# The order of VectorE's normalisation and its minimum of transposed maxima in a windowed attention step

### Which function is being tuned?

```
xn = layernorm(x)
scores = einsum('bhsd,bhswd->bhsw', q, kw) / hd ** 0.5    # kw: the last 64 keys of each query
attn = softmax(where(valid, scores, -inf))
s = einsum('bhsw,bhswd->bhsd', attn, vw) ... @ Wo.T
g = silu(ffn(xn))                                         # gate, top 4 of 16 experts, shared expert
out = x + s * g
```

### Which lines change?

VectorE issues `normalise(m, p)` (L1012) directly behind `value_sum(m, p)` (L1005) and ahead of `minus_max(j, k)` (L989). The waits of each instruction stay as they are: `normalise` waits for the sum and the reciprocal, `minus_max` for TensorE's transposition of the maxima.

```diff
                 if rows:
                     denominator(m, p)
                     value_sum(m, p)
+                if rows:
+                    normalise(m, p)
                 if not tail:
                     minus_max(j, k)
-                if rows:
-                    normalise(m, p)
```

### What did one profiled run look like?

How to read it: one execution, slowest core, us unless ns; L and a number is a source line. 1 busy time by engine, 2 the same in 40 slices (tenths; PEclk the granted TensorE clock), 3 DMA queues, 4 the chain that set the end, 5 groups by cost and what they waited for, 6 DMA issues and landing times.

```text
span 429.5 us, 15378 instructions
## 1 busy us (share of the span) xinstructions
PE 395.0 (92%) x5438; PEld 317.1 (74%) x5503; DVE 331.6 (77%) x865; ACT 296.1 (69%) x622; POOL 309.1 (72%) x287
## 2 busy tenths in 40 slices
PE   6788999999979999999989898899999999999996
PEld 5566677777757777667757687788888888888873
DVE  6798667568895655546555699799999999999993
ACT  3724565655536666575755689689998989898993
POOL 4206988745537979999556688588888888888883
PEclk9999999999998999999999999899999999999999
DMA  8830222200002455355996366648484939393700
GB/s 207 221 72 0 73 78 80 74 1 2 1 0 83 140 161 157 122 179 171 226 256 207 68 120 121 113 107 157 101 162 94 164 82 172 85 174 82 133 13 19
DMA packets 57312, 48.08 MB, mean 112 GB/s; under 512 B 14400, under 2 KB 53696, under 8 KB 55744
## 3 DMA queue, kind: packets, MB, share of 16 engines
q1 hardware_dynamic: 57280, 47.68, 46.9%
HBM read 24.85 MB, written 22.81 MB: 111 GB/s over the span
## 4 chain that ended last, share of the span: by engine, by line
PE 69%; POOL 10%; DVE 7%; issue 5%; ACT 4%; DMA 2%; SPq 1%; POOLq 1%; ACTq 0%; DVEq 0%
PE bank L1253 11%; PE bank L1239 9%; PE bank L1066 9%; PE bank L1068 9%; PE bank L1067 9%; POOL h_lo L509 4%; PE bank L1237 4%; PE bank L1271 3%; PE bank L1272 3%; PE bank L1282 2%; PE bank L1173 2%; PE bank L1246 2%; PE bank L1085 2%; POOL head_row L453 2%; DMA q_scr<-qk_part 2%
## 5 line engine op out<-in xcount | busy, mean ns | idle before, releaser
L509 POOL TENSOR_TENSOR h_lo<-hid,h_hi 128x512 fp32r<-128x512 f32 x72 | 93.2, 1297 | 63.2 <-ACT h_hi L662 42.9
L982 DVE TRANSPOSE_TENSOR_REDUCE mx<-bank 128x16 f32<-128x512 f32 x128 | 84.2, 696 | 4.7 <-PE bank L1239 2.3
L545 POOL TENSOR_TENSOR work<-sil,work 128x512 f16<-128x512 f32 x64 | 72.9, 1160 | 18.6 <-ACT work L699 13.9
L545 POOL TENSOR_TENSOR work<-hid,work 128x512 f16<-128x512 f32 x64 | 73.0, 1162 | 17.6 <-ACT work L699 10.7
L938 DVE TENSOR_TENSOR sil<-sil,bank 128x512 f32<-128x512 f32 x64 | 43.9, 686 | 47.7 <-PE bank L1068 39.8
L657 ACT ACTIVATE sil<-bank 128x512 f32<-128x512 f32 x72 | 43.0, 597 | 51.9 <-PE bank L1068 51.4
L1253 PE MATMUL bank<-nm_f,head_row 128*128 128x32 bf16 x2048 | 61.0, 176 | 0.0
L1253 PEld LDWEIGHTS bank<-nm_f,head_row 128*128 128x128 bf16 x2048 | 56.0, 96 | 0.5
L662 ACT CAST h_hi<-hid 128x512 fp32r<-128x512 f32 x72 | 44.2, 613 | 10.5 <-DVE hid L941 8.5
L941 DVE TENSOR_TENSOR hid<-sil,bank 128x512 f32<-128x512 f32 x64 | 44.0, 687 | 4.0 <-PE bank L1173 1.8
L692 ACT ACTIVATE hid<-bank 128x512 f32<-128x512 f32 x64 | 34.7, 595 | 9.4 <-PE bank L1253 7.8
(11 more groups left out here) (215 smaller groups left out, 1021.2 us busy)
## 6 DMA issues: line engine op xcount, KB each, us to landing
v_win<-v_scr SPq DMA_DIRECT2D x16, 400.0 KB, 3.2
q_stack<-q_scr SPq DMA_DIRECT2D x16, 384.0 KB, 7.4
k_stack<-k_scr SPq DMA_DIRECT2D x8, 480.0 KB, 5.9
shared<-k_scr SPq DMA_DIRECT2D x8, 480.0 KB, 5.9
v_scr<-v_tok SPq DMA_DIRECT2D x8, 400.0 KB, 2.5
q_scr<-qk_part SPq DMA_DIRECT2D x16, 192.0 KB, 2.1
x_all<-in_L_attn_x SPq DMA_DIRECT2D x8, 256.0 KB, 3.4
q_scr<-qk_part SPq DMA_DIRECT2D x16, 128.0 KB, 2.0
```

What stands on the lines that cost most here:

```text
L509: nc.gpsimd.tensor_tensor(h_lo[h][:, :], hid[h][:, :], h_hi[h][:, :].bitcast(f32), ALU.subtract).then_inc(hlo_ok, 1)
L545: nc.gpsimd.tensor_tensor(p_lo[k], prob[k][:, :], p_hi[k], ALU.subtract).then_inc(plo_ok, 1)
L982: nc.vector.tensor_reduce(mx[k % 2][:, h * 2 * POS:(h + 1) * 2 * POS], ps_s[(k * HALVES + h) % SBANKS][:, :].rearrange("p (n q) -> p n q", ...
```

### How long did it take before?

| what | value |
|---|---|
| profiled execution, its own time | 431.26 us |
| its span | 429.5 us |
| TensorE busy over the span | 395.0 us (92%) |
| VectorE busy over the span | 331.6 us (77%) |
| ScalarE busy over the span | 296.1 us (69%) |
| GpSimd busy over the span | 309.1 us (72%) |
| TensorE busy from 320 to 360 us | 38.08 of 40 us |
| VectorE busy from 320 to 360 us | 38.67 of 40 us |
| ScalarE busy from 320 to 360 us | 36.53 of 40 us |
| GpSimd busy from 320 to 360 us | 33.31 of 40 us |
| the instructions that swap, L989 and L1012 | 265 ns each on average |

### What did the forecast say?

The prediction took VectorE as the limit in the attention steps: 7.3 us of stalls less some 1 to 2 us at late maxima, net about 6 us, so 432.8 + 6.0 = 438.8 us, with a range of 435.8 to 441.5.

### Did it help?

The kernel now needs 1.1% more time.

| what | before | changed |
|---|---|---|
| median of all runs, us | 433.62 (6 runs, 432.0 to 434.62) | 438.6 (6 runs, 437.2 to 441.9) |
| ratio to before, 95% interval | | 1.011 (1.0082 to 1.0138) |
| span of the profiled execution, us | 429.5 | 435.5 |
| VectorE busy, us | 331.6 | 337.3 |
| TensorE busy, us | 395.0 | 398.7 |

The change makes the kernel slower by 1.1%, or 4.8 us (3.6 to 6.0 by the interval). The number of instructions of every engine is the same; VectorE's busy time grows by 5.7 us.

A forecast was written before the change was run, and what follows sets the result against it.

The forecast's parts named there:

- VectorE sets the pace of the attention steps: Attention steps: VectorE takes 2.72 us per step, its instructions back to back with no wait for another engine in between.
- the prediction's rival: TensorE and ScalarE pace with VectorE, stall falls into slack, five short waits go: 430.3 us; over 0.5% faster had chance 0.05.
- the stall of the normalisation behind the sum it reads: VectorE, each step: normalisation starts 0.53 us behind the sum's start, against 0.41 for the minimum; 0.12 us, 61 steps, 7.3 us.
- The later minimum does no harm: Minimum comes some 0.3 us later, but the step-ending subtraction moves only by the stall; TensorE has other work before using it.
- The 1 to 2 us that late maxima would give back: About one step per batch, 7 batches: normalisation fills the wait, the 0.12 us stall vanishes, up to 0.2 us more saved.
- the five short waits: VectorE's waits for transposed maxima besides the 2.5 us one: about half a microsecond each, 2.5 us in all.

### Why was the prediction right?

**VectorE sets the pace of the attention steps: right.** In the settled steps of the kernel before (all behind the first 16), VectorE's instructions stand one behind the other, 2.70 us a step. That it was the limit was tested apart from the change: a spare reciprocal in each step of the kernel before, which takes 0.11 us of VectorE's queue, made the kernel slower (438.39 us beside 433.27, ratio 1.0150, 1.0095 to 1.0205). Eight settled steps took 0.72 us more, of 0.88 put in. So the prediction's rival, that TensorE and ScalarE set the pace as well and the stall falls into slack, does not hold there.

**The main cause of the loss is the stall of the normalisation behind the sum it reads, 0.12 us a step: right.** The prediction took it that the minimum had covered the time until the sum's result is there, and that the normalisation would now stand waiting for it. The distance from the sum's start to the next instruction's start went from 0.41 to 0.53 us, and eight settled steps from 22.01 to 23.04 us. With the changed order kept and this dependence taken away (each normalisation reads, and waits for, the sum of the block before), the distance was 0.41 us again, eight steps took 22.02 us, and the kernel 432.34 us beside 433.27 of before, against 438.6 us for the change. The prediction had read the 0.53 us from one of the last three steps of the kernel before, where no minimum stands in between; that reading carried over to the full steps to within 0.01 us, but for the first step of each batch, where the distance was 0.61 to 0.62 us.

The Trainium skill, Perfetto Trace Analysis, section "Optimizing Scalar/DVE Operations", says that the part of an instruction's profiled latency in which its write is acknowledged overlaps with the next instruction. The trace shows an overlap for independent neighbours, of 0.08 us: 0.41 us between starts for a sum recorded with 0.49 us. The normalisation that needed the sum had none of it. The Trainium skill, VectorE: DVE Perf Modes, section "The DRAIN you can't avoid", says of eight copies in a row that a semaphore after each costs nothing extra. For this pair the measurement decides: the same two instructions, in the same order, were 0.53 us apart with the dependence and 0.41 us without it. Both kernels have a semaphore there. What went was the wait for the sum just issued and the reading of it, and no run parts these two.

**The later minimum does no harm: right as far as it was tested.** In the changed kernel it starts 0.74 us behind the sum, before 0.41. A kernel in which it starts 0.60 us behind the sum, with the gated product as cover for the sum, took 433.05 us, ratio 1.0012 (0.9975 to 1.0050). The last 0.13 us of the delay is the stall itself and was not tested apart. TensorE's shift waited 0.7 us for the low part that follows the minimum, in the whole attention part of the changed kernel.

**The 1 to 2 us that late maxima would give back: this step failed, and its size came out by luck.** The prediction held that VectorE waits for late maxima about once in each batch, and that the normalisation, moved ahead of them, fills that wait, so that the stall vanishes there. It took the five short waits of the total for these. The trace of the kernel before has them mostly elsewhere:

```profile
240.32 0.28 DVE L989 TENSOR_REDUCE nm_f<-bank 32x32 f32<-32x128 f32 x1 [0.38 <-PE bank L1246]
...
242.77 0.28 DVE L989 TENSOR_REDUCE nm_f<-bank 32x32 f32<-32x128 f32 x1 [0.61 <-PE bank L1246]
...
245.68 0.28 DVE L989 TENSOR_REDUCE nm_f<-bank 32x32 f32<-32x128 f32 x1 [0.80 <-PE bank L1246]
...
353.88 0.28 DVE L989 TENSOR_REDUCE nm_f<-bank 32x32 f32<-32x128 f32 x1 [0.18 <-PE bank L1246]
```

The first three lie in the first three steps of the attention, which have no normalisation to put in. Of the other two, the one of 0.49 us lies, like the long one of 2.53 us, in the first 16 steps with a normalisation (shown further down), and only the one of 0.18 us in a settled batch.

In each settled batch of the kernel before, the first step did have its minimum late, 0.62 to 0.67 us behind the sum in place of 0.41, and in the one looked at it started at 375.87 us, 0.04 us after TensorE's transposition of the maxima (375.56 to 375.83 us). In the changed kernel the normalisation stood in that place and started 0.61 to 0.62 us behind the sum as well, though it does not need the maxima; this step grew by only 0.03 us. But the step ahead of it grew by 0.24 us, twice the stall: at its end VectorE stood idle for 0.2 us, until TensorE's scores were there, where it had stood 0.1 us before. A batch of eight settled steps took 0.37 us over eight plain steps in the kernel before (22.01 - 8 x 2.705) and as much after the change (23.04 - 8 x 2.833): nothing was given back there. What sets this 0.37 us no run shows. VectorE's timeline of the changed kernel at such a step:

```profile
377.69 0.19 DVE L994 TENSOR_TENSOR nm_f<-nm_f 32x32 bf16<-32x32 f32 x1
378.09 1.31 DVE L982 TRANSPOSE_TENSOR_REDUCE mx<-bank 128x16 f32<-128x512 f32 x2 [0.21 <-PE bank L1239]
379.33 0.23 DVE L1001 RECIPROCAL bank<-bank 128x16 f32<-128x16 f32 x1
379.47 0.49 DVE L1005 TENSOR_REDUCE o_sum<-bank 128x128 f32<-128x384 f32 x1
380.09 0.29 DVE L1012 TENSOR_TENSOR o_norm<-o_sum,bank 128x128 f32<-128x128 f32 x1
```

60 stalls of 0.128 us would be 7.7 us, and the 60 steps from the fourth to the last lost 6.47, so 1.2 us did go missing. All of it lies in the first 16 of them, which lost 0.85 us where 16 stalls would cost 2.05. There the kernel before waited for the maxima in earnest, as its own VectorE timeline shows:

```profile
267.19 0.49 DVE L1005 TENSOR_REDUCE o_sum<-bank 128x128 f32<-128x384 f32 x1
270.22 0.28 DVE L989 TENSOR_REDUCE nm_f<-bank 32x32 f32<-32x128 f32 x1 [2.53 <-PE bank L1246]
...
275.62 0.49 DVE L1005 TENSOR_REDUCE o_sum<-bank 128x128 f32<-128x384 f32 x1
276.60 0.28 DVE L989 TENSOR_REDUCE nm_f<-bank 32x32 f32<-32x128 f32 x1 [0.49 <-PE bank L1246]
```

So about as much went missing as was forecast, but in another place. Whether the new order filled these waits or the start merely fell out another way is not settled: in the kernel with the changed order and no dependence these 16 steps took 48.63 us, as long as in the changed kernel (48.65), and in the kernel before 47.80.

**The total.** Net 6 us was forecast and 4.8 us measured (3.6 to 6.0). The time of 438.8 us agrees with the measured 438.6 more closely than the sum does, and that closeness is luck: the kernel before came out at 433.62 us over six runs and not at the 432.76 from which the forecast began.

### What carries over to other kernels?

On an engine whose queue is full, the order of its instructions is not free even where their number and their work stay the same: put an independent instruction between a producer and its consumer. Price an instruction there by the distance to the next start, and look for a place in the same profile where the new neighbours already stand side by side; that row gave the 0.12 us before anything was built. Look up where the waits of a total lie before counting on them: of the 5.0 us for the maxima, 1.8 lay in steps that have no normalisation, and 3.0 in two waits near the start. A move that fills a rare wait is worth little if it uncovers a dependence in every step, here in 61.

### What did the runs show of the hardware that was not expected?

The consumer's own record is longer too: the normalisation took 0.29 us directly behind its sum, and 0.27 us with an instruction between or with the dependence away. The dependence need not be the reason: the minimum, which does not need the sum, took 0.28 us behind a wait in the kernel before, and mostly 0.26 us where it overlapped the sum.

Two reciprocals of the same source in a row are 385.86 - 385.72 = 0.14 us apart, in the kernel with the spare one, and the sum follows the second after 385.98 - 385.86 = 0.12 us in place of 0.14, so that doubling an instruction cost 0.11 to 0.12 us of queue though its record says 0.20 to 0.22.

The low part of the maxima, which writes from the 33rd partition on, and the row maximum behind it never started before the record ahead had ended, in any kernel here, in the 61 steps that have all the instructions: in the changed kernel 392.23 - 391.93 = 0.30 us for a product of 0.27 us, and 392.45 - 392.23 = 0.22 us for a low part of 0.19 us, where other independent neighbours overlap by 0.07 to 0.09 us. The Trainium skill, VectorE: DVE Perf Modes, section "Two Vector instructions with no wait between them", states that an instruction whose output starts in another group of 32 partitions than the last output to the same memory is held until all earlier ones have finished. The trace agrees with it in both places; no run here gave the low part another place to write to, which would test it.

The times of one kernel spread by over 1%, and the slower ones mostly go with a lower granted clock of TensorE (1.0 is full speed): the kernel with the gated product between sum and minimum took 430.27 us at a mean granted clock of 0.996 and 433.25 to 436.33 us at 0.984. A change of 1% needs several runs on each side, and the step lengths of a trace were steadier than the times: those of eight settled steps lay within 0.05 us of each other in every kernel.
